# Row 0's rank product taken from x^T itself, four mixings at a time, an output product split by contraction, and one queue of loads in a new order

### Which function is being tuned?

```python
xn = layernorm(x)
delta = shift_by_one_token(xn) - xn
xp = tanh((xn + delta * mu0) @ W_x0.T)                 # 5 x 32 columns: the rank product
mus = einsum('blnr,hnr->blnh', xp.reshape(B, T, 5, R), W_x2) + x_bias
r, k, v, g = (xn + delta * mus[i]) @ W_i.T             # projections
w = tanh((xn + delta * mus[1]) @ W_w1.T) @ W_w2.T + b_w2
o = rwkv6_scan(r, k, v, -exp(w), bonus)                # 4 heads
s = (groupnorm(o) * gn_w + gn_b) * silu(g) @ W_o.T
f = gelu(xn @ binarize(w1).T + b1) @ binarize(w2).T + b2
out = x + s * silu(f)
```

### What does the change do?

- Row 0's rank product: the sum (x^T + delta·mu0)·W is written as x^T·((1−mu0)·W) plus the shifted x^T·(mu0·W). ScalarE makes the two scaled weights (`wx0_now`, `wx0_prev`), and TensorE adds four products instead of two. Row 1 keeps `mix0`. In both rows the 64 columns of w's part are made for the two halves of the tokens side by side.
- `x_transpose` of row 1 moves behind row 0's `w_rank`; VectorE's and ScalarE's steps for row 1 move back as well. `fill` products, which nothing reads, stand around row 0's rank product.
- Row 0's four other mixings go four at a time into four PSUM buffers, `mus_quad`; row 1 keeps pairs.
- `o_proj` is split by its contraction: each half of the channels is multiplied for both halves of the tokens. `keep_warm` goes.
- The loads stand in a new order in SyncE's queue, with x in halves; ScalarE issues `mu0` and row 0's second half. Of `wx2` only the parts that are used are loaded.
- |w2| is summed by one VectorE reduction instead of one ScalarE and three GpSimd operations, and the lists of steps of all engines are put in a new order.

```diff
+        rank_loads = [(wx2_s[rows, k, :], wx2[rows, k, :]) for rows, k in
+                      ((slice(0, 4 * R), MW), (slice(0, R), MR), (slice(R, 2 * R), MK),
+                       (slice(2 * R, 3 * R), MV), (slice(3 * R, 4 * R), MG))]
...
+        proj_loads = [(wp_f[:, :, WR], wr), (wp_f[:, :, WK], wk), (u_s, bonus), (planes_s[:, 1:2], low_rows)]
+        loads = [(wp_f[:, :, WV], wv), (wp_f[:, :, WG], wg), (masks_f, level_masks), (ident_q, ident_pair),
+                 (ones_s, head_ones), (b2_s, b2), (gnw_s, gn_w), (gnb_s, gn_b), (wo_s, wo)]
...
+        def mix_bank(p, o, a):
+            if p == 0:
+                return (o - 1 if o else 4 + a), (1 + a if o else 1)
+            if o == 0:
+                return a, NPART + 1
+            return (o - 1) % 2, NPART + (2 if o < 3 else 4) + a
...
+        NPART = 2
+        mix_banks = [front_ps[:, 0:T], front_ps[:, T:2 * T], back_ps[:, 0:T], back_ps[:, T:2 * T],
+                     ffn_ps[:, 0, :], ffn_ps[:, 1, :]]
...
-            for dst, src in first_loads:
-                sp.dma_start(dst[:], src).then_inc(first_loaded, 16)
-            do(load_x, ROW1)
+            do(load_x, ROW0, 0)
+            sp.dma_start(wx0_s[:, :, :], wx0).then_inc(wx0_loaded, 16)
+            sp.dma_start(ident_s[:, :], ident).then_inc(ident_loaded, 16)
+            sp.dma_start(w1_cols_s[:, :], w1_cols).then_inc(w1_cols_loaded, 16)
             for dst, src in rank_loads:
-                sp.dma_start(dst[:], src).then_inc(rank_loaded, 16)
+                sp.dma_start(dst, src).then_inc(rank_loaded, 16)
+            sp.dma_start(w1_rows_s, w1_rows).then_inc(w1_rows_loaded, 16)
             for dst, src in mix_loads:
                 sp.dma_start(dst[:], src).then_inc(mix_loaded, 16)
-            sp.dma_start(w1_cols_s[:, :], w1_cols).then_inc(w1_cols_loaded, 16)
-            sp.dma_start(w1_rows_s, w1_rows).then_inc(w1_rows_loaded, 16)
+            do(load_x, ROW1, 0)
+            do(load_x, ROW1, 1)
+            for dst, src in proj_loads:
+                sp.dma_start(dst[:], src).then_inc(proj_loaded, 16)
             sp.dma_start(w2_cols_s, w2_cols).then_inc(w2_cols_loaded, 16)
             for dst, src in loads:
                 sp.dma_start(dst[:], src).then_inc(const_loaded, 16)
...
+            def load_mu0(n, p):
+                act.dma_start(mu0_s[:, :], mu0).then_inc(mu0_loaded, 16)
+            def wx0_split(n, p):
+                act.wait_ge(wx0_loaded, 16)
+                act.wait_ge(mu0_rest, 1)
+                for a in range(HB):
+                    act.activation(wx0_prev[:, a, :], wx0_s[:, a, :], ACT.Copy, scale=mu0_s[:, a:a + 1])
+                    act.activation(wx0_now[:, a, :], wx0_s[:, a, :], ACT.Copy, scale=keep_s[:, a:a + 1])\
+                        .then_inc(wx0_ready, 1)
...
-                for k in range(2):
-                    wait(act, mus_psum[k], NMU * (p - 1) + (NMU if b else 1))
-                act.activation(xp_s[:, b, :], front_ps[:, b * T:(b + 1) * T], ACT.Tanh).then_inc(xp_ready, 1)
+                for k in (range(4) if b else (4, 5)):
+                    wait(act, mus_psum[k], HB * p if b else p)
+                width = T if b else HT
...
+            do(load_mu0, ROW0)
+            do(load_x, ROW0, 1)
+            do(wx0_split, ROW0)
             do(x_out, ROW0)
+            do(sign_in, ROW0)
             do(x_high, ROW0)
-            do(x_out, ROW1)
-            do(sign_in, ROW0)
             do(xp_tanh, ROW0, 0)
             do(xp_tanh, ROW0, 1)
             do(gelu, ROW0, 0)
+            do(sign_out, ROW0)
             do(w_tanh, ROW0)
-            do(sign_out, ROW0)
+            do(x_out, ROW1)
+            do(x_high, ROW1)
             do(gelu, ROW0, 1)
-            do(abs_out, ROW0)
...
+            def mu0_keep(n, p):
+                pool.wait_ge(mu0_loaded, 16)
+                pool.tensor_scalar(keep_s[:, :], mu0_s[:, :], -1.0, 1.0, ALU.mult, ALU.add).then_inc(mu0_rest, 1)
...
+            def ln_apply(n, p, h):
+                dve.wait_ge(ln_rstd, 2 * p + h + 1)
+                wait(dve, xnT_psum, 2 * (p - 1) + h + 1)
+                for c in range(h * HC, (h + 1) * HC):
+                    dve.tensor_scalar(xn[:, c, :], xt[:, p, c, :], meanvar[:, p, c, 0:1],
+                                      rstd[:, p, c:c + 1], ALU.subtract, ALU.mult).then_inc(xn_ready, 1)
...
+            def w2_sum(n, p):
+                dve.wait_ge(w2_cols_loaded, 16)
+                dve.tensor_reduce(w2_abs[:, :], w2_cols_s.rearrange("p m d -> p d m"), AX_X, ALU.add,
+                                  apply_absolute_value=True).then_inc(w2_abs_done, 1)
...
-            do(ln_stats_step, ROW0)
-            do(ln_apply, ROW0)
-            do(ln_stats_step, ROW1)
-            do(ln_apply, ROW1)
+            do(ln_stats_step, ROW0, 0)
+            do(ln_stats_step, ROW0, 1)
+            do(ln_apply, ROW0, 0)
+            do(ln_apply, ROW0, 1)
             do(shift, ROW0, 0)
-            do(mix0, ROW0, 0)
             do(shift, ROW0, 1)
             do(x_low, ROW0)
-            do(mix0, ROW0, 1)
+            do(alpha_in, ROW0)
+            do(place_ww2, ROW0)
+            do(ln_stats_step, ROW1, 0)
+            do(ln_stats_step, ROW1, 1)
+            do(mix, ROW0)
+            do(ln_apply, ROW1, 0)
+            do(mix_part, ROW0, 1, 0)
+            do(ln_apply, ROW1, 1)
+            do(mix_part, ROW0, 2, 0)
+            do(mix_part, ROW0, 3, 0)
+            do(mix_part, ROW0, 4, 0)
             do(shift, ROW1, 0)
-            do(alpha_in, ROW0)
+            do(mix0, ROW1, 0)
             do(shift, ROW1, 1)
-            do(mix, ROW0)
-            do(place_ww2, ROW0)
-            do(mix0, ROW1, 0)
+            do(mix_part, ROW0, 1, 1)
+            do(mix_part, ROW0, 2, 1)
             do(mix0, ROW1, 1)
-            do(mix_pair, ROW0, 1, 0)
+            do(mix_part, ROW0, 3, 1)
+            do(w2_sum, ROW0)
+            do(mix_part, ROW0, 4, 1)
+            do(centre_wv, ROW0)
+            do(alpha_out, ROW0)
+            do(bonus_in, ROW0)
+            do(scale_gn, ROW0)
+            do(x_low, ROW1)
+            do(diagonal_out, ROW0)
+            do(mix, ROW1)
+            do(mix_part, ROW1, 1, 0)
             do(masks_in, ROW0)
-            do(mix_pair, ROW0, 1, 1)
...
+            def x_transpose(n, p, h):
+                once(pe, ident_loaded, n, 16)
+                wait(pe, xh_ready, p)
+                wait(pe, xnT_ready, HB * p)
+                for a in range(HB):
+                    wait(pe, mixed[4 + a], p)
+                for c in range(h * HC, (h + 1) * HC):
+                    pe.wait_ge(xn_ready, C * p + c + 1)
                     for a in range(HB):
-                        last = pe.transpose(x_halves[p][:, a, c * P:(c + 1) * P],
+                        last = pe.transpose(ffn_ps[:, a, c * P:(c + 1) * P],
...
+                if p:
+                    pe.wait_ge(wx0_loaded, 16)
+                    sums = [(y0_ready, a + 1, wx0_s[:, a, :], y0[:, a, :]) for a in range(HB)]
+                else:
+                    pe.wait_ge(wx0_ready, HB)
+                    pe.wait_ge(zeros_ready, 1)
+                    sums = [(xnT_ready, HB * p + a + 1, w[:, a, :], xnT[:, p, a, first:first + T])
+                            for a in range(HB) for w, first in ((wx0_now, 1), (wx0_prev, 0))]
+                for k, (ready, count, w, y) in enumerate(sums):
+                    begin, end = k == 0, k == len(sums) - 1
+                    pe.wait_ge(ready, count)
+                    for t in range(2):
+                        last = mm(front_ps[2 * R * t:2 * R * (t + 1), 0:HT],
+                                  [(w[:, 0:2 * R], y[:, t * HT:(t + 1) * HT])], start=begin, stop=end)
+                    if end:
+                        last.then_inc(rank_psum, 1)
+                    last = mm(front_ps[:, T:2 * T], [(w[:, P:2 * P], y)], start=begin, stop=end)
+                last.then_inc(rank_psum, 1)
...
-            def mus_halves(n, p, parts, before):
+            def mus_parts(p, a, outputs):
                 for t in range(2):
-                    for b, (k, a, q) in enumerate(parts):
+                    for o in outputs:
+                        b, count = mix_bank(p, o, a)
                         if t == 0:
-                            wait(pe, mixed[b], before)
-                        rows, cols = slice(R * q, R * q + R), slice(t * HT, (t + 1) * HT)
-                        last = mm(front_ps[:, b * T + cols.start:b * T + cols.stop],
-                                  [(wx2_s[rows, k, a * P:(a + 1) * P], xp_s[rows, int(k != MW), cols])])
+                            wait(pe, mixed[b], count - 1)
+                        rows, cols = slice(R * (o - 1), R * o), slice(t * HT, (t + 1) * HT)
+                        last = mm(mix_banks[b][:, cols],
+                                  [(wx2_s[rows, ORDER[o], a * P:(a + 1) * P], xp_s[rows, 1, cols])])
                         if t:
```

(171 more changed lines are left out.)

250 lines of the change are left out of this document (119 added, 131 removed).

### Where does the old version spend its time?

How to read it: one execution, slowest core, us unless ns; L and a number is a source line. 1 busy time by engine, 2 the same in 40 slices (tenths; PEclk the granted TensorE clock), 3 DMA queues, 4 the chain that set the end, 5 groups by cost and what they waited for, 6 DMA issues and landing times.

```text
span 131.7 us, 3023 instructions; the slowest of 8 cores (130.2 to 131.7 us)
## 1 busy us (share of the span) xinstructions
PE 117.7 (89%) x1237; PEld 74.5 (57%) x1237; DVE 84.4 (64%) x154; ACT 62.8 (48%) x85; POOL 70.2 (53%) x61
## 2 busy tenths in 40 slices
PE   4991299999999999999999999899978899999970
PEld 2440263456543875556657668397555567786550
DVE  0545699497580308879794581634867699668972
ACT  3006064889949431463158569812355642612600
POOL 3030300009999964392649999898455553359100
PEclk9999657999999999999999999999999999999998
DMA  3599999800000000000000000000000000100024
GB/s 113 152 258 321 373 325 258 235 0 7 0 0 0 0 0 5 0 0 5 0 0 7 0 0 7 0 0 5 0 5 0 0 7 0 63 22 0 0 89 150
DMA packets 6269, 7.93 MB, mean 60 GB/s; under 512 B 1776, under 2 KB 5488, under 8 KB 5872
## 3 DMA queue, kind: packets, MB, share of 16 engines
q1 hardware_dynamic: 6256, 7.75, 18.8%
HBM read 6.70 MB, written 1.05 MB: 59 GB/s over the span
## 4 chain that ended last, share of the span: by engine, by line
PE 74%; DVE 8%; DMA 6%; ACT 4%; issue 3%; SPq 1%; POOL 1%; DVEq 0%
PE front_ps L1015 21%; PE proj_ps L1015 19%; PE back_ps L1015 12%; PE hid_ps L1015 10%; PE ffn_ps L1015 9%; DMA xt<-in_x 6%; DVE RK L808 3%; PE back_ps L1026 1%; DVE PT L795 1%; DVE stats L662 1%; ACT hf L353 1%; SPq L314 1%; ACT RK L392 1%; DVE xn L678 1%; PE back_ps L1208 1%
## 5 line engine op out<-in xcount | busy, mean ns | idle before, releaser
L556 POOL TENSOR_TENSOR hl<-hf,hh 128x512 f16<-128x512 f32 x16 | 18.5, 1157 | 22.8 <-ACT sign L455 15.2
L353 ACT ACTIVATE hh<-hid_ps,b_s,alpha 128x512 f16<-128x512 f32 x16 | 12.5, 781 | 20.4 <-PE hid_ps L1015 19.3
L706 DVE SCALAR_TENSOR_TENSOR yy<-front_ps,xb_s,delta 128x512 f32<-128x512 f32 x20 | 14.1, 745 | 7.6 <-issue 5.3
L291 POOL TENSOR_TENSOR yy<-yy,xnT 128x1024 f32<-128x1024 f32 x8 | 17.7, 2230 | 0.0
L547 POOL TENSOR_TENSOR RK<-RK,D 128x256 f32<-128x256 f32 x10 | 8.6, 855 | 14.1 <-PE back_ps L1015 14.1
L1015 PE MATMUL proj_ps<-yy,wp_f 128*128 128x512 f32 x32 | 15.1, 596 | 0.0
L1015 PE MATMUL ffn_ps<-sign,hh 128*128 128x256 f16 x64 | 14.9, 274 | 0.0
L1015 PE MATMUL ffn_ps<-sign,hl 128*128 128x256 f16 x64 | 14.8, 273 | 0.0
L795 DVE COPY_PREDICATED PT<-masks_s,back_ps 128x512 f32<-128x512 uint8 x12 | 10.9, 908 | 3.9 <-PE back_ps L1015 3.9
L1015 PE MATMUL hid_ps<-xh,sign 128*128 128x512 f16 x32 | 12.2, 383 | 0.4 <-ACT hf L353 0.4
L353 ACT ACTIVATE hf<-hid_ps,b_s,alpha 128x512 f32<-128x512 f32 x16 | 12.4, 776 | 0.0
(11 more groups left out here) (109 smaller groups left out, 207.1 us busy)
## 6 DMA issues: line engine op xcount, KB each, us to landing
xt<-in_x SPq DMA_DIRECT2D x2, 512.0 KB, 6.1
w_cols_s<-in_w_cols SPq DMA_DIRECT2D x1, 1024.0 KB, 8.4
vf<-in_w_rows SPq DMA_DIRECT2D x1, 1024.0 KB, 11.0
gate<-in_w_cols SPq DMA_DIRECT2D x1, 1024.0 KB, 13.7
out_y<-xt SPq DMA_DIRECT2D x4, 256.0 KB, 2.2
wx_s<-in_wx SPq DMA_DIRECT2D x1, 640.0 KB, 9.6
wx_s<-in_wx SPq DMA_DIRECT2D x1, 256.0 KB, 6.1
wp_f<-in_wv SPq DMA_DIRECT2D x1, 256.0 KB, 11.9
```

The costliest lines, as they stand in the source:

```text
L291: eng.tensor_tensor(y, y, xnT[:, p, :, 1:T + 1], ALU.add).then_inc(y_ready[o], 1)
L353: last = act.activation(dst[:, m % 2, :], hid_ps[:, :], ACT.Gelu, bias=b1_s[:, m:m + 1], scale=alpha1[:, m:m + 1])
L556: pool.tensor_tensor(hl[:, m % 2, :], hf[:, m % 2, :], hh[:, m % 2, :], ALU.subtract)\
L706: dve.scalar_tensor_tensor(yy[:, o, a * T:(a + 1) * T], front_ps[:, b * T:(b + 1) * T], xb_s[:, a, k:k + 1], delta[:, p, a, :], ALU.add, A ...
```

### How fast was the old version?

| what | value |
|---|---|
| time, median of three runs | 134.67 us |
| the profiled execution's own time | 133.63 us |
| its span on the slowest core | 131.7 us |
| TensorE (PE) busy | 117.7 us, 89% |
| VectorE (DVE) busy | 84.4 us, 64% |
| GpSimd (POOL) busy | 70.2 us, 53% |
| ScalarE (ACT) busy | 62.8 us, 48% |
| PE's share of the chain that ended last | 74% |

### Did it help?

Faster: a run takes 3.7% less time than it did.

The changed kernel takes 129.19 us (median of four runs, 129.0 to 129.24) against 134.35 us before: a ratio of 0.9631, 95% interval 0.9581 to 0.968, or 5.2 us less. The forecast was 127.3 us, between 124 and 131. In some executions of several of the kernels, of the one before too, the cores of one or more pairs ran most of the time at a granted clock near 0.82; ratios go by the executions without such cores, and of the kernel whose rank product was regrouped, where all four had some, only the other cores are used.

What follows compares the result with a forecast made beforehand. The prediction took TensorE to bound the kernel, with one long pause at the start. Its terms, 4 + 2.3 + 0.9 − 0.9 + 0.8, made about 7 us saved, for 127.3 us, between 124 and 131.

Steps and rivals of the forecast that it cites:

- the 7 us of the sum: Whole kernel: gains at the start, mixings and end, with row 1's rank product and transposes as losses, about 7 us together.
- The levels: Row 1's scan levels: some of the gain may go into waits on VectorE and GpSimd; no size given.
- a risk: Start: row 1's x lands late behind two 1 MB weights, TensorE at half clock, about 138 us; slower by over 2%: 0.04.
- About 5.1 us: Row 0's rank product: four products with the 64-column halves overlapped come to about 5.1 us, an estimate.
- 0.9 us shorter: Row 1's rank product on TensorE: loses about 0.9 us from its 3.43 us.
- About 4 us: Start: first mixing near 20 us instead of 24.8 us, which VectorE may hold to a gain of about 4 us.
- About 2.3 us: Row 0's other mixings on TensorE: two quads replace four pairs of 1.06 us, saving about 2.3 us.
- 0.5 to 1 us: End: split output product starts on the first half of the channels, replacing 1.94 us of idle products; saves 0.5 to 1 us.
- 2.3 + 0.9 − 0.9 + 0.8: Behind the start: quads save 2.3, row 1's shorter rank product 0.9, its returning transposes cost 0.9, the end saves 0.8 us.

### Why was the prediction right, and where it was not?

The direction and the range were right: 129.19 us against 134.35, forecast 127.3. (The terms of the sum, 7.1 us, off the 134.67 us known then give 127.6 us.) The gain of 5.2 us is smaller than the 7 us of the sum, and it is made up differently.

**The main cause has two parts of about the same size: row 0 starts earlier and without a break (2.15 us), and the stretch of row 1's scan levels is shorter, for the most part by fewer waits of TensorE (2.39 us).** The slowest core of each profiled execution, cut at the same events:

| stretch | before, us | after, us | shorter by |
|---|---|---|---|
| start to VectorE's first mixing | 24.98 | 22.83 | 2.15 |
| to row 1's first scan level on TensorE | 65.10 | 65.06 | 0.04 |
| to row 1's last transposes | 30.88 | 28.49 | 2.39 |
| to VectorE's last operation | 8.16 | 7.89 | 0.27 |
| to the end of the span (the last store) | 2.58 | 2.93 | −0.35 |
| span | 131.7 | 127.2 | 4.5 |

The medians of the times differ by 5.2 us, 0.7 us more than these two spans.

*The start.* TensorE's 5.37 us pause for row 1, and the half clock behind it, are gone, and VectorE's first mixing begins 2.15 us sooner. The end follows that start one for one. With row 1 put back ahead of row 0's rank product the first mixing came 3.4 us later and the kernel took 132.6 us, 3.4 us more; with the old order of the loads alone it came 4.2 us later and the kernel took 133.38 us, 4.2 us more. On all eight cores of the changed kernel and of these two, VectorE's last operation comes 100.9 to 102.2 us behind its first mixing, wherever that begins between 21.6 and 27.0 us; in the kernel before it was 104.1 us on all eight. In both runs the first mixing came later than in the kernel before (26.23 and 27.04 us against 24.98), so they show that a later start passes whole to the end, and not which share of the 2.15 us belongs to row 1's place and which to the loads. Nor is an early start enough by itself: with row 1, and with it w1's sum, moved back in the kernel before, the first mixing came at 23.26 us, but the kernel took 146.25 us, because the rank input, w1's sign and w1's sum came late in turn and TensorE, in these pauses, fell to 1.2 GHz.

*The levels: the wrong sign.* The forecast feared new waits on VectorE and GpSimd there. From row 1's first level to its last transposes TensorE was idle for 2.15 us before and for 0.77 us after; the rest of the 2.39 us is work that stands elsewhere now. This is read from the traces; no run undid those lists alone, so which step of them did it is open.

**The forecast left the order of the loads out of its sum.** It named that order only as a risk, that row 1's x might land late behind two 1 MB weights; that did not happen (VectorE took row 1's statistics at 19.29 us without a wait). In the changed kernel the order is needed: w1's sign and its sum stand ahead of row 0's rank tanh and first mixing in the lists of ScalarE and VectorE, and with the old order alone ScalarE waited 6.23 us for w1.

**"About 5.1 us" for row 0's rank product: too low, a step of the sum that failed.** It took 6.5 us (12.14 to 18.60 us). The overlap of the 64-column halves was right, but each term changes from 64 to 128 columns and back. With all 64-column products first, it took 5.4 us on cores at full clock, so each of the four terms had paid some 0.26 us for the change. The Trainium skill's TensorEngine Tiling (Array Packing), section Key Properties, says that changing the tiling mode, not just the tile, drains TensorE; the 1.0 us between the two orders agree. Row 1's rank product, forecast 0.9 us shorter, still took 3.3 us without its wait (3.43 us before); grouped it took 3.0 to 3.1 us, so the changes of shape explain some 0.2 us of that, and the rest is open.

**"About 4 us" at the start: 2.15 us.** The first mixing was forecast near 20 us instead of 24.8 us; it moved from 24.98 to 22.83 us. Some 1.4 us is missing because the rank product is longer. Then eight fill instructions ran until 20.42 us, though ScalarE's second rank tanh was done at 19.40 us, and a feed-forward step of 1.0 us stands between the two halves of the product that the first mixing waits for; what leaving either out would give was not tried.

**"About 2.3 us" for four mixings at a time: not from the order, and not seen at the end.** Made pair by pair into the same buffers, TensorE took as long for a group and the kernel 129.19 us again. By their starts the groups hold TensorE for 3.3 us, the four pairs before for 5.0 us; what the four buffers gave of that was not tried. The stretch that they stand in takes 65.1 us in both kernels, with row 1's transposes (1.1 us) and other work moved into it.

**"0.5 to 1 us" at the end: between 0.3 and 1.1 us.** With the idle products and TensorE's old order put back, the kernel took 130.31 us, 1.1 us more, but VectorE kept its new order in that run. Between the traces of before and after, the stretch from row 1's last transposes to VectorE's last operation shrank by 0.27 us.

Behind the start the sum forecast 3.1 us (2.3 + 0.9 − 0.9 + 0.8), and the table shows 2.7 us (0.04 + 2.39 + 0.27). That the two are close is luck: most of the 2.7 us came from row 1's levels, where the forecast expected a loss.

### What carries over to other kernels?

Where one engine is full behind its start, date the first step that feeds it: what moves that step moves the end, as 3.4 and 4.2 us did here one for one. Then cut both traces at the same events: here as much came from waits far behind the start, and a saving that leaves the events where they are (four mixings at a time) may be worth nothing. Before moving a block out of the way, follow every engine's list to the next wait, loads included; otherwise the pause moves to the next late input, and the clock goes with it. Group a TensorE sum by the shape of its products before counting on their overlap.

### What did the runs show of the hardware that was not expected?

- A change between 64- and 128-column products costs some 0.26 us per term in a sum of alternating shapes (1.62 us a term on average; 0.47 and 0.88 us with the shapes grouped, by the starts at 12.12, 14.00 and 17.54 us).
- In the kernel before with row 1 moved back, TensorE's clock stayed at 0.50 from 35 to 45 us on the profiled core although it was busy for all 10 us, after pauses of 1.7 and 1.4 us around 28 to 34 us. On core 1 of the same execution, after pauses of 1.7 and 0.8 us, it was 1.00 from 35 us on.
- VectorE's product for row 1's second rank input, both tensors in SBUF, took 2.52 or 2.53 us on the six cores where it began 0.01 to 0.03 us behind GpSimd's sum of a mixing, and 0.80 or 0.81 us on the two where it began 0.22 us ahead; the same step for the first half took 0.75 us. With the step two places up it met a GpSimd operation of 1.16 us: it took 1.69 or 1.70 us where the two began within 0.02 us, and 0.75 us where it began 0.22 to 0.24 us ahead, and there GpSimd's operation took 1.53 or 1.54 us. The Trainium skill's SBUF — State Buffer, section Who interferes with whom, says that a VectorE instruction with two SBUF inputs contends with a GpSimd instruction that reads SBUF; these times agree.
- VectorE's sum of |w2| over a strided view took 3.75 us, that of |w1|, with as many inputs, over a contiguous view 2.28 us. The first writes 256 sums per partition and the second 8, so whether the stride or the sums cost the time is open.
- Row 0's second half of x, issued on ScalarE at 1.19 us, landed 6.75 us later, after 7.9 us, beside the weights behind the first half; before, all of row 0's x was there at 4.49 us. The Trainium skill's DMA: Bandwidth & Descriptors, section Issuing engines are not separate DMA queues, says that loads of different issuing engines run on the same 16 DMA engines and interleave; the trace agrees.
